# Graph attention over eight cores: blocks of nodes loaded by ScalarE's queue beside the edges of SyncE's queue

### Which function is being tuned?

```python
H = X @ W_fc + b_fc
scores = (H @ w_att[:d])[:, None] + (H @ w_att[d:])[None, :] + b_att
scores = where(A > 0, scores, -1e9)          # A: 8192 x 8192, int32
alpha = softmax(scores, axis=1)
x = layernorm(x + alpha @ H)                 # x: 8192 x 256, float32
```

### Which lines change?

Blocks 0 and 1 are still issued by SyncE. Blocks 2 to 15 are issued by ScalarE, just ahead of the second part of the mask of the chunk before the one that they stood ahead of. Their destinations and semaphores are the same.

```diff
+        def load_nodes(engine, q):
+            engine.dma_start(x_all[:, q * JT:(q + 1) * JT, :], x_nodes[q].rearrange("p (t d) -> p t d", t=JT))\
+                  .then_inc(x_in[q], 16)
...
             sp.dma_start(consts[:, :], W_att).then_inc(consts_in, 16)
-            load_nodes(0)
+            load_nodes(sp, 0)
             for n, (b, h) in enumerate(CHUNKS):
-                if n:
-                    for q in LOADED_AT[n]:
-                        if q != NB - 1:
-                            load_nodes(q)
                 if n == RAW:
                     sp.wait_ge(mask0_set, JT)
                 elif n > RAW:
...
                     for piece, (first, end) in enumerate(zip(PIECES_AT[n], PIECES_AT[n][1:])):
-                        if piece and NB - 1 in LOADED_AT[n]:
-                            load_nodes(NB - 1)
                         sp.dma_start(raw[:, n % RAW, first:end], edges(n, piece)).then_inc(raw_there(n, piece)[0], 16)
...
                 for part in range(len(PART_AT[n]) - 1)[first:last]:
+                    if part == 1:
+                        for q in LOADED_AT.get(n + 1, ()):
+                            load_nodes(act, q)
                     at = mask_part(n, part)
                     if at.start in PIECES_AT[n]:
                         act.wait_ge(*raw_there(n, PIECES_AT[n].index(at.start)))
```

More of the change, by code:

```diff
@@ L375, in edges @@
                 return adjT[b, h, P * first:P * end].rearrange("(p w) -> p w", p=P)
-            def load_nodes(q):
-                sp.dma_start(x_all[:, q * JT:(q + 1) * JT, :], x_nodes[q].rearrange("p (t d) -> p t d", t=JT))\
-                  .then_inc(x_in[q], 16)
             sp.dma_start(consts[:, :], W_att).then_inc(consts_in, 16)
-            load_nodes(0)
+            load_nodes(sp, 0)
             for n, (b, h) in enumerate(CHUNKS):
-                if n:
-                    for q in LOADED_AT[n]:
-                        if q != NB - 1:
-                            load_nodes(q)
                 if n == RAW:
@@ L394, in _ @@
                     for q in LOADED_AT[0]:
-                        load_nodes(q)
+                        load_nodes(sp, q)
                 else:
                     for piece, (first, end) in enumerate(zip(PIECES_AT[n], PIECES_AT[n][1:])):
-                        if piece and NB - 1 in LOADED_AT[n]:
-                            load_nodes(NB - 1)
                         sp.dma_start(raw[:, n % RAW, first:end], edges(n, piece)).then_inc(raw_there(n, piece)[0], 16)
```

### What does the profiler show before the change?

One profiled execution on the slowest core, in us unless ns is written; L12 is line 12 of the kernel. 1 busy time (PEld: TensorE's weight loads), 2 busy tenths in 40 slices (PEclk: granted clock), 3 DMA queues, 4 the chain that ended last, 5 costly groups with the idle time before them and its releaser, 6 DMA issues.

```text
span 154.0 us, 3328 instructions; the slowest of 8 cores (152.2 to 154.0 us)
## 1 busy us (share of the span) xinstructions
PE 136.6 (89%) x1191; PEld 116.8 (76%) x1191; DVE 115.9 (75%) x400; ACT 116.0 (75%) x186; POOL 27.3 (18%) x53
## 2 busy tenths in 40 slices
PE   7968839957999878999999999999999999999950
PEld 7857628746888667888888788888886877899830
DVE  1379496697639399889897989895967759758791
ACT  3244669587999784989979689999886899864540
POOL 4300300500070000071000050025000700005260
PEclk9999999999999999999999999999999999999995
DMA  5999999999999999999999999999999997000024
GB/s 158 234 313 304 343 346 321 335 330 349 332 330 326 333 361 330 347 332 318 344 341 334 342 326 318 352 330 334 320 345 333 326 343 252 34 0 0 26 121 139
DMA packets 9235, 43.50 MB, mean 283 GB/s; under 512 B 1024, under 2 KB 1280, under 8 KB 6528
## 3 DMA queue, kind: packets, MB, share of 16 engines
q1 hardware_dynamic: 9216, 43.26, 84.5%
HBM read 42.21 MB, written 1.05 MB: 281 GB/s over the span
## 4 chain that ended last, share of the span: by engine, by line
DMA 67%; PE 12%; ACT 7%; DVE 6%; issue 3%; POOL 1%; SPq 1%; ACTq 0%; POOLq 0%
DMA raw<-in_adjT 67%; PE banks L876 7%; ACT mask L508 6%; DVE G L638 2%; PE banks L293 2%; PE banks L299 2%; ACT G L488 2%; PE banks L266 1%; DVE mask L725 1%; POOL e L454 1%; DVE xsum L665 1%; DVE y L309 1%; DVE stats L314 1%; POOL rstd L327 0%; SPq L400 0%
## 5 line engine op out<-in xcount | busy, mean ns | idle before, releaser
L876 PE MATMUL banks<-G,mask 128*128 128x257 f16 x1024 | 117.8, 273 | 9.5 <-ACT mask L508 5.6
L876 PEld LDWEIGHTS banks<-G,mask 128*128 128x128 f16 x1024 | 98.2, 97 | 26.4 <-issue 9.6
L508 ACT ACTIVATE mask<-raw,step_bias 128x1024 f16<-128x1024 int32 (+1 forms) x71 | 70.2, 1033 | 15.7 <-DMA raw<-in_adjT 15.4
L454 POOL TENSOR_TENSOR e<-euler,above 128x4 f32<-128x4 f32 (+1 forms) x15 | 18.2, 1225 | 99.0 <-DVE above L623 99.0
L638 DVE SCALAR_TENSOR_TENSOR G<-x_all,e,G 128x256 f16<-128x256 f32 x64 | 26.9, 481 | 8.3 <-ACT G L488 8.3
L488 ACT ACTIVATE G<-x_all,e 128x256 f16<-128x256 f32 x64 | 27.2, 496 | 3.2 <-POOL e L454 2.6
L596 DVE CUSTOM_DVE_ANT_0 junk_dve<-x_all,wd 128x256 bf16<-128x256 f32 x60 | 21.6, 420 | 0.6 <-DMA x_all<-in_x_nodes 0.4
L646 DVE TENSOR_SCALAR banks<-banks,e 128x257 f32<-128x257 f32 x28 | 11.7, 486 | 8.7 <-PE banks L876 4.9
L665 DVE TENSOR_TENSOR xsum<-xsum,x_all 128x1024 f32<-128x1024 f32 x14 | 17.1, 1220 | 0.0
L498 ACT ACTIVATE banks<-banks,e 128x257 f32<-128x257 f32 x28 | 10.6, 435 | 0.1
L327 POOL TENSOR_TENSOR rstd<-mv,mhalf 128x1 f32<-128x1 f32 x8 | 4.5, 566 | 21.3 <-DVE mv L318 21.2
(11 more groups left out here) (85 smaller groups left out, 73.1 us busy)
## 6 DMA issues: line engine op xcount, KB each, us to landing
raw<-in_adjT SPq DMA_DIRECT2D x21, 1024.0 KB, 17.4
raw<-in_adjT SPq DMA_DIRECT2D x22, 512.0 KB, 16.5
x_all<-in_x_nodes SPq DMA_DIRECT2D x16, 512.0 KB, 17.0
out<-y SPq DMA_DIRECT2D x1, 512.0 KB, 3.6
consts<-in_W_att SPq DMA_DIRECT2D x1, 259.5 KB, 2.6
out<-y SPq DMA_DIRECT2D x1, 256.0 KB, 3.3
out<-y SPq DMA_DIRECT2D x2, 128.0 KB, 2.6
```

Of the source, the lines that this page charges most:

```text
L454: nc.gpsimd.tensor_tensor(e[:, cols], euler[:, 0:JT + with_factor], above[:, cols], ALU.pow).then_inc(e_set, 1)
L508: nc.scalar.activation(mask[:, n % MSK, at], raw[:, n % RAW, at], ACT.Sigmoid, bias=step_bias[:, 0:1], scale=200.0).then_inc(mask_set, 1)
L876: return nc.tensor.matmul(bank(h * IT + i)[:, 0:E1], mask[:, n % MSK, at:at + P], g_slot(b)[:, t, part, 0:E1], start=(b == 0 and t == 0 an ...
```

### How fast was the old version?

| what | value |
|---|---|
| device time, median of 3 runs | 154.78 us (154.75 to 155.33) |
| the profiled execution's own time | 155.79 us |
| its span, slowest core | 154.0 us (cores 152.2 to 154.0) |
| TensorE matmul busy | 136.6 us (89%) |
| VectorE busy | 115.9 us (75%) |
| ScalarE busy | 116.0 us (75%) |
| HBM read | 42.21 MB |
| share of the chain that ended last | DMA 67%, PE 12%, ACT 7%, DVE 6% |

### What did the forecast say?

The prediction took the DMA engines (about 330 GB/s) and TensorE as nearly full. Late blocks 14 and 15 (0.4 to 1.9 us) with smaller losses at blocks 2, 3 and 13 made plus 1.4 us: 156.2 us, range 154.0 to 158.8 us.

### What happened to the run time?

The kernel now needs 9.3% more time.

The changed kernel took 169.75 us (median of 4, 169.21 to 170.17) against 155.06 us before (median of 4, 154.75 to 156.66): 1.0925 times as long, 95% interval 1.0882 to 1.0968. It is 14.7 us slower, with every core of the profiled execution slower (162.7 to 167.9 us against 152.2 to 154.0 us). Bytes are the same, 42.21 MB read.

What follows compares the result with a forecast made beforehand.

Steps and rivals of the forecast that it cites:

- smaller losses of the same kind at blocks 2, 3 and 13: Late landing of these node blocks was to add the rest of the forecast plus 1.4 us, beyond blocks 14 and 15.
- the term for blocks 14 and 15: At the last maximum's diagonal, late nodes make VectorE 1.5 to 3 us later; 0.4 to 1.9 us left after a gap.
- as late: Block 15 was claimed as late against 116.04 us as block 14, landing at 111.6 to 113.2 us, against 110.18 us.
- a gap of 1.1 us between the products of two chunks: On TensorE between the end of chunk 28 and chunk 29 at 129.25 us; was to take up part of the lateness.
- a half to a third of the rate: Share of 330 GB/s for a 0.5 MB node block while edges keep the rest: 3.2 to 4.8 us.
- The last edges should land when they do now: In the DMA queues: the change moves no byte away and adds none, so the last edges' landing time stays.
- still has waits for edges to hide most of: In ScalarE's stream: 14 added issues, 0.51 us for one, were to be mostly hidden by its waits for edges.
- TensorE already waits for this diagonal, so the lateness goes straight into it: At the last maximum's diagonal TensorE already waited 0.34 us at 118.14 us, so VectorE's lateness was to pass on directly.
- Edges that no longer stand behind nodes land earlier: Strongest way to a faster kernel: at the start ScalarE and TensorE get a microsecond ahead, ending at 153.6 us.

### Why was the prediction wrong?

The direction was right, the size was not: plus 1.4 us was forecast, in a range of 154.0 to 158.8 us, and plus 14.7 us was measured.

**The main cause of the measured time.** ScalarE issues a block of nodes only one part of a mask ahead of the chunk in which VectorE scores it, and blocks 12 and 13 only in the middle of that chunk (the kernel's lists score them in chunks 20 and 21, not in 21 and 22 as the description of the kernel before has it). So the blocks land too late; the longest wait of VectorE, 4.49 us, is for block 12. VectorE, in order, waits 22.9 us for them in all (2.9 before), so the diagonal of a segment's maximum comes late, and TensorE waits 16.0 us for these diagonals (1.3 before). With blocks 2 and 3 back in SyncE's queue and the other twelve still issued by ScalarE, but two chunks earlier, the kernel took 156.98 us (155.63 before, on the same chip); with those twelve at the late place it took 170.21 us. So it is the moment of the issue; the second queue and ScalarE's work of issuing together are left with 1.35 us at most. With all loads in SyncE's one queue, but the nodes two chunks further back, one execution took 161.67 us and showed the same waits, 13.6 us on VectorE and 7.7 us on TensorE.

**The step that failed: "smaller losses of the same kind at blocks 2, 3 and 13".** The prediction took the place of blocks 14 and 15 for the costliest, gave it 0.4 to 1.9 us of the forecast plus 1.4 us, and put all others into the rest, at most 1.0 us. The last pair cost nothing: block 14 landed 4.9 us after its issue at 120.00 us, within the 3.7 to 5.3 us forecast, and TensorE took the last diagonal at 133.03 us without a wait, since it was itself behind by then. The others cost 6.75 us (block 3), 1.70 (block 6), 2.81 (block 9) and 4.07 us (block 13). These four sum to 15.3 us. The mechanism was the one named, but not where the sum had priced it: this term, held to be at most 1.0 us, was mis-sized, and blocks 6 and 9 were not in it. That the forecast has the right sign owes nothing to the term that made up most of it.

**Two readings of the trace before, in the term for blocks 14 and 15.** The prediction called block 15 "as late" as block 14. By its own reckoning ScalarE issues it after the first part of the mask of chunk 25 (111.09 + 1.15 us), and with 0.5 us and 3.2 to 4.8 us more it lands at 115.9 to 117.5 us against 116.04 us, between 0.1 us early and 1.5 us late. And it let a gap of 1.1 us between the products of two chunks take up part of the lateness. TensorE's timeline has other products in that gap, and only 0.32 us of idle time, which is itself a wait for VectorE:

```profile
111.09 1.15 ACT L508 ACTIVATE mask<-raw,step_bias 128x1024 f16<-128x1024 int32 x1 [0.26 <-DMA raw<-in_adjT]
...
128.10 0.83 PE L869 MATMUL banks<-xsum,ones 128*128 128x127 f32 x6
129.25 4.62 PE L876 MATMUL banks<-G,mask 128*128 128x257 f16 x40 [0.32 <-DVE G L638]
```

Neither decides the outcome, as this place cost nothing.

**Why those places are worse.** Three things add up, and the prediction used one. Blocks 2 and 3 are issued together at 14.8 us. In the changed kernel's trace of the queues the first packets of nodes are seen only from 17 to 19 us on (2 of them, 0.01 MB), and between 19 and 31 us nodes get 29 to 34% of the engines' time, as edges move 8 KB in a packet and nodes 4 KB, and both queues move nearly as many packets (374 and 365). So the pair's second block lands after 14.84 us. With the edges in packets of 4 KB too, the same block was scored 12.2 us after the issue and not 15.3 us, and the change cost a ratio of 1.0749, on another chip, in place of 1.0925. The prediction had a half to a third of the rate, which holds, but counted one block where two or three stand in the queue, and no time before the first packet beyond the issue. The Trainium skill, in "DMA: Bandwidth & Descriptors" under "Queues, rings and completion order", says that a DMA engine goes round the queues packet by packet. The trace agrees, with 66 packets of edges to 65 of nodes from 29 to 31 us.

**"The last edges should land when they do now".** The rate held, 339 GB/s from 12 to 34 us against 331 before, but not throughout: ScalarE stood idle for 7.07 us up to 77.31 us, ahead of columns of G whose weights GpSimd began only at 76.02 us, so masks and therefore the requests of edges stopped, and one slice moved 72 GB/s. The last edges landed by 138 us and not by 134 us. The Trainium skill, on the same page under "Issuing engines are not separate DMA queues", says that issuing from several engines saves only the issuing time; the 339 against 331 GB/s agree, as little bandwidth comes of the second queue.

**That ScalarE's stream "still has waits for edges to hide most of" the 14 issues.** They were hidden, though its waits for edges fell from 15.4 to 1.9 us. ScalarE's timeline in the changed kernel, at one of them:

```profile
50.85 0.51 ACT L482 ACTIVATE G<-x_all,e 128x256 f16<-128x256 f32 x1 [2.78 <-issue]
51.04 0.34 ACTq L357 DMA_DIRECT2D x_all<-in_x_nodes  x1
51.27 1.29 ACT L482 ACTIVATE G<-x_all,e 128x256 f16<-128x256 f32 x3
```

The issue runs beside the activation of 0.51 us, and the next one starts at 51.27 us as if there were none.

**"TensorE already waits for this diagonal, so the lateness goes straight into it".** It held at the places above: 14.7 us more waiting. Two terms were missing. TensorE gave back 5.6 us of its earlier waits for masks and columns of G. And each long wait costs again in the clock: the mean granted clock was 0.90 of full speed from 12 to 34 us and 0.92 from 98 to 120 us, stretches that hold the waits of 6.75 and 4.07 us and so a mixture of 2.4 and 1.2 GHz, against 1.00 in both before. The same two products with the diagonal took 0.80 us after those waits and 0.49 us after shorter ones, and TensorE was busy 4.9 us longer for the same work. The length of the wait alone does not sort them: with blocks 2 and 3 back in SyncE's queue they took 0.80 us after a wait of 2.61 us, and here 0.49 us after one of 2.81 us.

**"Edges that no longer stand behind nodes land earlier".** This way to a faster kernel was there, but bought nothing: at chunk 2 TensorE's wait for the mask fell from 2.41 to 1.56 us, and the product began at 21.67 instead of 23.07 us, 1.4 us ahead, of which the wait at 32.14 us took all.

### What carries over to other kernels?

A load's place in one full first-in-first-out queue is also its lead time: here each block of nodes had some 17 us of it. Who moves a load to another queue must issue it earlier by what it then takes under full load, with its neighbours in the same queue counted (here up to 17 us for 0.5 MB), not by its size over the bandwidth. When one such wait is removed, look at whether the next block inherits it before counting the gain: with blocks 2 and 3 back in SyncE's queue, 6.75 us at block 3 became 6.54 us at block 6, and the time stayed (170.21 us).

### What did the runs show that was not expected?

While both queues had loads in flight, they moved nearly equal numbers of packets, so the one with 8 KB rows got more bytes than the one with 4 KB rows: 2.68 to 1.36 MB from 19 to 31 us of the changed kernel. From 29 to 31 us it was 0.44 to 0.26 MB, and 0.37 to 0.36 MB once both had 4 KB.

With edges in flight, nodes asked for at 14.8 us and at 51.04 us on the other queue had moved only two packets by 19 and by 55 us, about 4 us later. It is not the same everywhere: the block asked for at 120.00 us had moved four packets by 122 us and landed at 124.9 us. What the delay is made of was not tried.

Splitting chunks 1 to 20 of the edges into two pieces, with no other change, cost the kernel before 1.3%: 160.17 us against 158.34 us, 1.0129 times as long (1.0094 to 1.0164).
